# A graph kernel's copies of stored counts, from 33 rows of 48 columns to two halves of 33 rows of 24

**Profile.** One profiled execution on the slowest core, in us unless ns is written; L12 is line 12 of the kernel. 1 busy time (PEld: TensorE's weight loads), 2 busy tenths in 40 slices (PEclk: granted clock), 3 DMA queues, 4 the chain that ended last, 5 costly groups with the idle time before them and its releaser, 6 DMA issues.

```text
span 2998.7 us, 83630 instructions
## 1 busy us (share of the span) xinstructions
PE 2448.5 (82%) x21481; PEld 1786.9 (60%) x21482; DVE 2822.2 (94%) x5734; ACT 2453.5 (82%) x5640; POOL 2136.2 (71%) x2200
## 2 busy tenths in 40 slices
PE   6677777777777777777777777776899999999998
PEld 5455555555555555555555555554677777777777
DVE  8899999999999999999999999998899999999998
ACT  6788888888888888888888888886777777777775
POOL 6677777777777777777777777775766666666664
PEclk9899999999999999999999999997999999999999
DMA  4232332323323323233323233232455555555553
GB/s 111 57 92 76 92 94 76 92 81 89 92 80 89 92 76 93 84 84 92 88 82 92 78 92 92 76 92 92 123 154 157 152 158 153 157 151 158 152 158 112
DMA packets 227275, 315.49 MB, mean 105 GB/s; under 512 B 115456, under 2 KB 176065, under 8 KB 214721
## 3 DMA queue, kind: packets, MB, share of 16 engines
q1 hardware_dynamic: 158370, 274.80, 28.1%
q0 software_dynamic: 68864, 40.21, 9.6%
HBM read 192.39 MB, written 122.41 MB: 105 GB/s over the span
## 4 chain that ended last, share of the span: by engine, by line
PE 40%; issue 17%; POOL 14%; DVE 13%; DMA 6%; ACT 6%; DVEq 2%; SPq 1%; ACTq 0%; POOLq 0%
POOL z_split L518 14%; PE banks L917 12%; PE banks L998 11%; PE last_bank L974 9%; DMA z_split<-table,idx 4%; DVE space_edges L1282 4%; ACT space_keys L675 3%; PE banks L891 3%; DVE space_keys L1489 2%; ACT space_nodes L765 2%; DMA idx<-in_src 2%; DVE h_split L1384 2%; DVE space_edges L1275 1%; PE banks L903 1%; DVE space_edges L1498 1%
## 5 line engine op out<-in xcount | busy, mean ns | idle before, releaser
L518 POOL DMA_INDIRECT z_split<-table,idx x1564 | 1521.5, 973 | 521.4 <-issue 478.7
L917 PE MATMUL banks<-w_sb,space_edges 128*128 128x256 f32 x3136 | 786.7, 395 | 295.6 <-DVE space_edges L1282 293.0
L917 PEld LDWEIGHTS banks<-w_sb,space_edges 128*128 128x128 f32 x3136 | 594.8, 196 | 453.5 <-ACT space_edges L651 184.0
L568 POOL DMA_INDIRECT z_split<-table,idx x588 | 575.0, 978 | 284.7 <-issue 151.7
L822 PE MATMUL win_bank<-onehot,space_keys 128*32 128x128 f32 x3128 | 377.8, 274 | 155.6 <-DVE space_keys L1314 155.4
L660 ACT ACTIVATE space_edges<-neg_iota,places 128x128 f32<-128x128 f32 x1564 | 476.5, 395 | 0.0
L822 PEld LDWEIGHTS win_bank<-onehot,space_keys 128*32 128x32 f32 x3128 | 325.6, 110 | 232.6 <-DVE acc_sb L1232 227.0
L687 ACT ACTIVATE space_nodes<-banks 128x396 bf16<-128x396 f32 x576 | 285.3, 495 | 207.5 <-PE banks L903 202.9
L1293 DVE TENSOR_REDUCE space_keys<-space_edges 128x256 f32<-128x2048 f32 x196 | 444.5, 2268 | 0.0
L998 PE MATMUL banks<-space_keys,is_part 128*128 128x396 bf16 x1788 | 390.5, 335 | 55.9 <-DVE space_keys L1489 24.9
L765 ACT ACTIVATE space_edges<-banks 128x1188 bf16<-128x1188 f32 x298 | 334.9, 1162 | 115.6 <-PE banks L998 115.3
(11 more groups left out here) (142 smaller groups left out, 3279.4 us busy)
## 6 DMA issues: line engine op xcount, KB each, us to landing
pre_table<-space_nodes SPq DMA_DIRECT2D x96, 1188.0 KB
places<-pre_table SPq DMA_DIRECT2D x288, 396.0 KB
z_split<-table,idx POOLq DMA_INDIRECT x2152
space_keys<-in_edge_t SPq DMA_DIRECT2D x196, 128.0 KB
idx<-in_src SPq DMA_DIRECT2D x196, 4.0 KB
sh<-in_sh SPq DMA_DIRECT2D x196, 16.0 KB
table<-h_split SPq DMA_DIRECT2D x5, 384.0 KB, 2.3
x_nm<-in_x SPq DMA_DIRECT2D x1, 1568.0 KB, 6.8
```

What stands on the lines that cost most here:

```text
L518: pool.indirect_dma_start(out=z[j][:, t, :], out_offset=None, in_=table_dram, in_offset=bass.IndirectOffsetOnAxis(ap=idx[j][:, t:t + 1], a ...
L568: pool.indirect_dma_start(out=z_split[u][:, t, :], out_offset=None, in_=table_2, in_offset=bass.IndirectOffsetOnAxis(ap=idx[u][:, t:t + 1] ...
L917: mm = pe.matmul(w_ps[q][:, t, :], hid[q][:, t * P:(t + 1) * P], w2_sb[:, :], start=True, stop=True)
```

**Old kernel.**

- median of 3 runs: 3000.12 us
- profiled execution, its own time: 3000.46 us
- its span: 2998.7 us
- busy in the span: PE, DVE, ACT, POOL: 82%, 94%, 82%, 71%
- granted TensorE clock, mean: 0.979
- copies of stored counts (L1498): 288, three in each of 96 pairs
- start of the first and of the last copy: 2129.8 and 2971.7 us
- chain that ended last, 2180 to 2990 us: L998 and L974 on PE: 37.3% and 28.2%
- the same: L1489, L1498 (`space_edges`), L1487 on DVE; L765 (`space_nodes`) on ACT: 6.5%, 5.2%, 2.7%; 5.8%

**Reference program.**

```python
h = relu(layernorm(x)); x = x + _L0_gnn_ref(h, edges, ...)
h = relu(layernorm(x)); x = x + _L1_gnn_ref(h, eps, src, dst)

def _L1_gnn_ref(feat, eps, edge_src, edge_dst):
    neigh = jax.ops.segment_sum(feat[edge_src], edge_dst, num_segments=feat.shape[0])
    return (1.0 + eps) * feat + neigh
```

**Modification.** Both operands of the copy get one more dimension, outermost: the 48 columns of a slot are taken as two halves of 24, first all 33 slots with the first half, then all 33 with the second. The same elements go to the same places. Nothing else is changed.

```diff
                 rows = slice(SLOTS_BANK * q, SLOTS_BANK * (q + 1))
-                dve.tensor_copy(counts[u][:, rows, 0:PRE * SPAN], pre_sb[:, rows, :]).then_inc(s_pre_copied, 1)
+                dve.tensor_copy(counts[u][:, rows, 0:PRE * SPAN].rearrange("p s (h c) -> p h s c", h=2),
+                                pre_sb[:, rows, :].rearrange("p s (h c) -> p h s c", h=2)).then_inc(s_pre_copied, 1)
```

**After the run.** Change in run time: -0.24%.

The changed kernel takes 2993.56 us (median of 17 runs, 2990.86 to 2997.39), the kernel before 3000.65 us beside it (17 runs). The ratio is 0.9976, 95% interval 0.9969 to 0.9984: faster by about 0.24%. The profiled execution after has a span of 2991.8 us at a mean granted clock of 0.981, against 2998.7 us at 0.979.

A forecast was written before the change was run, and what follows sets the result against it. With VectorE relieved, TensorE was to bound each of 96 second-layer pairs: 8.2 us of work, 8.3 with leftover waits on ScalarE. That is 0.5 us less per pair, 48 us in all, giving 2952 us, range 2932 to 2984.

The forecast's parts named there:

- The copy's new pace: VectorE's copy in second-layer pairs: from 965 ns to about 0.56 us, the pace of the key compares.
- The reason given: Old copy: destination in an odd number of rows, source one run, so no second port; half the pace VectorE reaches.
- The rival, that short rows cost by themselves: VectorE's copy: 66 rows add 0.40 us, a pair takes about 9.8 us, ending near 3090 us; slower had chance 0.06.
- VectorE shed 1.2 us per pair: VectorE in a second-layer pair: three copies, 0.40 us less each, 1.2 us in all, 115 us over the kernel.
- What TensorE and ScalarE allow: Second-layer pair: TensorE's work comes to 8.2 us, with leftover waits on ScalarE 8.3 us.
- With leftover waits on ScalarE I expect 8.3: Second-layer pair: TensorE's 8.2 us plus waits on ScalarE give 8.3 us, 0.5 us less, times 96 = 48 us.
- the sum: TensorE's time in a pair: matmuls 3.1, 98 sums 4.2, windows 0.64, turn of a pair some 0.25, together 8.2 us.
- The direction: Whole kernel: faster by over 0.2% was given chance 0.88, within 0.2% 0.06, slower 0.06.

**Why the prediction was right in direction and wrong in size.**

The main cause of the small gain: the faster copies on VectorE hold up GpSimd's indirect gathers, from 973 to 1151 ns each, and six of them with 0.30 us of issue between them need 8.7 us of a pair that takes 8.72 us. With the copies fast and one of the six gathers left out, the kernel took 2964.2 us instead of 2993.6; the same gather left out of the kernel before changed nothing (2999.8 us). With all six gathers, and with the fast copy written as a tensor_scalar that adds a zero read from SBUF, the gathers took 1058 ns on the mean and the kernel 2966.1 us.

- The copy's new pace was right. It was forecast at 0.56 us from the compares' 0.255 ns per element, and it is 0.56 us. The reason given was an odd number of rows on one side against one run on the other. The odd number stood its test: 32 whole rows of 48 in one instruction took 550 ns. That the one run on the other side matters too wasn't tested. By the rule for the outermost dimension in the Trainium skill, "VectorE: DVE Perf Modes", section "Mode 2×_2P", this copy (33 rows against one run of 1584) was barred from the second port before and isn't after; both durations, 965 and 560 ns, agree.
- The rival, that short rows cost by themselves and the kernel ends near 3090 us, did not come: 66 rows of 24 columns take 0.56 us where 32 rows of 48 take 0.55. (Its price of 9.8 us a pair was not worked out from rows: VectorE was busy for 8.15 us of a pair, and 1.2 more make 9.35.)
- That VectorE shed 1.2 us per pair was right; its load in the second layer fell from 92% to 81%.
- What TensorE and ScalarE allow was put a little low, at 8.3 us a pair. Measured, with GpSimd out of the way, it is 8.41 us, which ends at 2963 to 2966 us and not at 2952. In all three kernels that end there TensorE is busy 96.5% of the time from 2180 to 2925 us, whether VectorE is busy 84, 87 or 93% of it. With this term alone the forecast would have missed by some 12 us and its range would have held.
- The step that failed: "With leftover waits on ScalarE I expect 8.3". After VectorE, the sum asked only TensorE and ScalarE for their needs. GpSimd does not appear in the sum, nor among the rivals. It was 65% busy in the window of the second layer and waited 127.8 us there for TensorE, but its need was 7.6 us of the 8.3 us pair that was forecast: 0.7 us of room, while 1.7 us per pair of fast copies was to run beside it. The gathers grew by 6 x 0.178 = 1.07 us, and with 8.7 us GpSimd's need passed that of all others.
- The direction came true with some luck: the chance was put on a gain of over 0.2%, and it was 0.24%. Nothing in the sum stopped the loss short of a slower kernel. With the same copies as 32 rows and 1 row the gathers took 1199 ns and the kernel 3018.5 us, 18 us slower than before.

That the fast copy and GpSimd can meet was to be had ahead of time. The Trainium skill, "SBUF — State Buffer", section "Who interferes with whom", says that a VectorE instruction in a two-port mode takes a port pair which GpSimd needs, and that of the two engines the one that issues first has it for its whole instruction while the other waits. That the two collide the changed kernel's trace bears out: gathers beside no fast copy take 0.974 us, beside one 1.26, beside two 1.68 us. With a full hold by each piece, an estimate by that section, a pair loses at most the three pieces' 1.7 us; measured are 1.07 us. That the ports are the reason no run here shows.

**What to carry to other kernels.**

Before making a VectorE instruction faster, write down for every engine what it needs per step, issue time between instructions included, and compare these with the new step time and not with the old one; a "65% busy" engine was 8% from the bound. A copy that nearly doubled its pace (965 to 560 ns) took time from GpSimd's gathers while it ran, so convert only as many copies as bring the step down to the next engine's need: one of three brought 37 us here, all three 7. Where the other engines' needs allow, try other forms of the same work, and read what they do from the duration of the gathers beside them, pair by pair: a mean can mix pairs that lose everything with pairs that lose nothing.

**What the runs showed of the hardware that was not expected.**

- Two forms of one operation at nearly the same pace go with different losses on GpSimd. Adding the constant 0.0 takes 561 ns and the gathers are at 1152 ns; adding a scalar read from SBUF takes 648 ns on the mean (612 at least) and they are at 1058 ns. The second mean hides two kinds of pair: 34 of 86 lose 1.3 to 1.6 us on their gathers, as with the first form, and 52 lose 0.12 us on the mean. The instants matter: 98 of the 262 pieces in the second form between 2200 and 2940 us start 0.01 to 0.06 us ahead of a gather, and these gathers take 0.94 to 0.95 us; 34 start 0.05 to 0.06 us behind the start of one, and it takes 1.52 us or more. In the changed kernel no piece starts at the first of these instants. The form seems to matter too: of the pieces that start 0.10 us behind a gather's start, 67 in the changed kernel go with gathers of 1.47 us or more, 11 in the second form with gathers of 1.00 us at most, at the form's usual 0.62 us for the piece. No run set form and instant apart, so how much of the 27 us each brings is open.
- The key compares, which also read their scalar from SBUF and run at 0.255 ns per element, show little in the gathers, but not nothing. In the kernel before, 84 of 503 gathers had two compares start during them and took 1.05 us; the others took 0.94 to 1.00. With one fast copy of three, 45 gathers beside two compares and no fast copy took 1.18 us. By the Trainium skill, "SBUF — State Buffer", section "Who interferes with whom", an instruction in a two-port mode keeps GpSimd out for its whole length, and the compares' pace is that of the fast copy. But a compare takes 0.52 us, and most gathers beside one compare took 0.94 to 0.96 us, so the measured loss is smaller, and the measurement decides. Why is open.
- An extra copy of one row of 48 columns (191 ns) behind each 32-row copy goes with gathers of 1199 instead of 1151 ns, enough to turn a gain of 7 us into a loss of 18.
